# Softplus in a fused Mamba and FFN kernel: log1p through artanh with two quadratic factors instead of four, delta one tick sooner

**Trace summary.** The page is one execution under the profiler, slowest core; times in us unless marked ns, Lnnn a source line. Parts: engine busy times, 40 slices in busy tenths (PEclk is TensorE's granted clock), DMA queues, the critical chain, the costliest instruction groups (busy, mean ns, idle before and its releaser), DMA issues.

```text
span 5056.2 us, 60580 instructions
## 1 busy us (share of the span) xinstructions
PE 3824.9 (76%) x14592; PEld 2135.5 (42%) x14592; DVE 4588.6 (91%) x4781; ACT 2842.7 (56%) x6114; POOL 3676.9 (73%) x2189
## 2 busy tenths in 40 slices
PE   2346878778696877868778686877879688687888
PEld 0013535444353444535345353544535344353555
DVE  3999999999999999999999999999999999999961
ACT  4556556556555556555555655556655555655531
POOL 4777777777787777778777787777777777777731
PEclk7668989889898998989898898998989889898989
DMA  4544545444354444444454354454444454353522
GB/s 134 159 123 127 155 121 151 142 148 125 122 149 125 149 144 132 137 131 148 130 157 137 113 153 124 137 148 147 122 131 143 127 159 139 113 151 121 153 83 78
DMA packets 332318, 680.80 MB, mean 135 GB/s; under 512 B 86849, under 2 KB 88129, under 8 KB 331905
## 3 DMA queue, kind: packets, MB, share of 16 engines
q1 hardware_dynamic: 331904, 676.19, 44.5%
HBM read 583.58 MB, written 92.27 MB: 134 GB/s over the span
## 4 chain that ended last, share of the span: by engine, by line
PE 37%; DVE 34%; issue 11%; DMA 5%; ACT 5%; SPq 4%; POOL 3%; DVEq 1%; ACTq 0%; POOLq 0%
PE misc L458 32%; DVE dA L911 16%; DVE states L921 11%; PE y L458 4%; DMA dd_scratch<-dd 3%; POOL states L803 2%; SPq L390 2%; ACT dA L614 2%; DVE misc L961 2%; DMA gate_up_w<-gu_scratch 1%; DVE stats L878 1%; SPq L371 1%; DVE xc L895 1%; DVE zs L937 1%; POOL dd L822 1%
## 5 line engine op out<-in xcount | busy, mean ns | idle before, releaser
L803 POOL TENSOR_TENSOR states<-dd_rep,b_rep 128x1024 f32<-128x1024 f32 x1024 | 2412.5, 2370 | 606.8 <-PE y L458 604.6
L911 DVE TENSOR_TENSOR_SCAN dA<-dA,carry,states 128x512 f32<-128x512 f32 x2048 | 2592.7, 1277 | 68.4 <-ACT dA L614 62.0
L614 ACT ACTIVATE dA<-dd_rep,a_neg 128x512 f32<-128x512 f32 x2048 | 1333.7, 685 | 1299.6 <-DVE states L921 1247.4
L458 PE MATMUL misc<-xnT,gate_up_w 128*128 128x256 f32 x6144 | 1509.1, 404 | 240.5 <-DVE zs L937 72.5
L458 PEld LDWEIGHTS misc<-xnT,gate_up_w 128*128 128x128 f32 x6144 | 1221.2, 203 | 657.1 <-issue 216.7
L921 DVE TENSOR_TENSOR states<-dA,c_rep 128x1024 f32<-128x1024 f32 x1024 | 1233.5, 1205 | 0.0
L458 PE MATMUL y<-states,fold 128*32 128x512 f32 x4096 | 608.9, 720 | 695.6 <-DVE states L921 695.6
L458 PE MATMUL misc<-down_w,hid 128*128 128x512 f32 x1536 | 709.8, 616 | 46.8 <-DVE hid L943 46.8
L458 PE MATMUL misc<-x_in,in_w 128*128 128x512 f32 x1024 | 517.5, 633 | 100.2 <-ACT xnT L705 42.1
L830 POOL TENSOR_TENSOR hid<-hid,up_f 128x256 f32<-128x256 f32 x384 | 279.2, 727 | 430.5 <-DVE hid L943 430.3
L458 PEld LDWEIGHTS y<-states,fold 128*32 128x32 f32 x4096 | 119.4, 121 | 1056.5 <-issue 732.3
(11 more groups left out here) (58 smaller groups left out, 2780.6 us busy)
## 6 DMA issues: line engine op xcount, KB each, us to landing
dd_rep<-dd_scratch SPq DMA_DIRECT2D x4096, 64.0 KB, 2.0
gate_up_w<-gu_scratch SPq DMA_DIRECT2D x384, 512.0 KB, 4.0
dd_scratch<-dd SPq DMA_DIRECT2D x128, 512.0 KB, 5.2
b_rep<-bc_scratch SPq DMA_DIRECT2D x256, 128.0 KB, 2.8
c_rep<-bc_scratch SPq DMA_DIRECT2D x256, 128.0 KB, 3.2
x_in<-xT_dram SPq DMA_DIRECT2D x32, 512.0 KB, 5.7
res<-x_dram SPq DMA_DIRECT2D x16, 1024.0 KB, 5.5
out_dram<-xn SPq DMA_DIRECT2D x16, 1024.0 KB, 4.4
```

The costliest lines, as they stand in the source:

```text
L458: return nc.tensor.matmul(out_, lhsT, rhs, start=(k == 0), stop=(k == n - 1), skip_group_check=True)
L614: nc.scalar.activation(dA[:, k % 2, j, :], dd_rep[:, r, 0, :], ACT.Exp, scale=a_neg[:, hh, BLK * b + r, 2 * p + j:2 * p + j + 1]).then_inc ...
L803: nc.gpsimd.tensor_tensor(states[:, k % SLOTS, :, :], dd_rep[:, r, 1, :].unsqueeze(1).broadcast_to([P, 2, T]), b_rep[:, 2 * p:2 * p + 2, : ...
L911: last = nc.vector.tensor_tensor_scan(dA[:, k % 2, j, :], dA[:, k % 2, j, :], states[:, k % SLOTS, j, :], carry[:, hh, BLK * b + r, n1:n1 ...
```

**Old kernel.**

| | before |
|---|---|
| median of 3 runs | 5028.6 us (5027.16 to 5050.12) |
| profiled execution, its own time | 5058.36 us, span 5056.2 us, mean granted TensorE clock 0.877 |
| VectorE (DVE) busy | 4588.6 us, 91% |
| TensorE (PE) busy | 3824.9 us, 76% |
| GpSimd (POOL) busy | 3676.9 us, 73% |
| ScalarE (ACT) busy | 2842.7 us, 56% |
| chain that ended last | PE 37%, DVE 34%, issue 11%, DMA 5%, ACT 5%, SPq 4%, POOL 3% |

**Task.**

```python
x = L0_attn_x
x = _layernorm(x + mamba_pair(x))               # fwd on x[..., :256], the other on flip(x[..., 256:])
x = _layernorm(x + ffn(x))                      # silu(x wg^T) * (x wu^T), then wd; 512 -> 1536 -> 512

def _mamba(x, ...):
    ...
    delta = jax.nn.softplus(jnp.einsum('blr,dr->bld', dt, dt_w) + dt_b)   # the change acts here
    dA = jnp.exp(delta[..., None] * A)
    dBu = delta[..., None] * Bm[:, :, None, :] * xc[..., None]
    ...
    # h = h * dA_t + dBu_t over time, y = sum over 16 states of h * C
```

**Patch.** It replaces log1p(e) made of a product of four quadratic factors in e by 2 artanh(z) with z = e/(2+e). Since 1 + tanh((|v| + ln 2)/2) = 4/(2+e), ScalarE computes a Tanh beside the Exp, VectorE multiplies (tanh + 1) by e to get 4z, ScalarE squares it and makes two shifted squares of z^2, and VectorE multiplies two factors in. Terms and 4z stand at tick +1, squares and factors at +2; delta and du on GpSimd move from +4 to +3 and the store from +5 to +4. D_HOLD goes from 3 to 2, so banks are given out anew.

```diff
+HALF_LN2 = 0.34657359027997264
+ARTANH_FACTORS = [(0.26541634884938364, 0.3363764337467604, 0.07940321911693156), (1.0, -0.7712173288078682, 2.0019206195176094)]
+NF = len(ARTANH_FACTORS)
...
-D_HOLD = 3
+D_HOLD = 2
...
-                    if "front" in parts and k - 5 in D_TICK:
-                        save_dd(c, hh, D_TICK.index(k - 5))
+                    if "front" in parts and k - 4 in D_TICK:
+                        save_dd(c, hh, D_TICK.index(k - 4))
...
                     nc.scalar.activation(misc[:, j.bank, :], misc[:, j.bank, :], ACT.Abs, bias=dt_bs[:, qn, b:b + 1]
                                          ).then_inc(s_abs, 1)
...
+                    if b == 0:
+                        act.wait_ge(s_conv, 4 * un + 4)
+                    else:
+                        act.wait_ge(s_z, n)
+                    act.wait_ge(s_abs, n + 1)
+                    nc.scalar.activation(tmp4[:, 3, :], misc[:, j.bank, :], ACT.Tanh, bias=sq_bias[:, NF:NF + 1], scale=0.5)
+                    nc.scalar.activation(misc[:, j.bank, :], misc[:, j.bank, :], ACT.Exp, scale=-1.0).then_inc(s_exp, 1)
 
                 def softplus_squares(b):
...
-                    for k in range(NF):
-                        if b > 0 and k < NF - 1:
-                            act.wait_ge(s_fac, (NF - 1) * (n - 1) + k + 1)
-                        elif b > 0:
-                            freed(act, MiscJob(c, hh, f"D{b - 1}", CH))
-                        root = LOG1P_LEAD ** 0.5 if k == 0 else 1.0
-                        nc.scalar.activation(tmp4[:, k, :], misc[:, j.bank, :], ACT.Square, bias=sq_bias[:, k:k + 1],
+                    act.wait_ge(s_z, n + 1)
+                    if b > 0:
+                        freed(act, MiscJob(c, hh, f"D{b - 1}", CH))
+                    nc.scalar.activation(tmp4[:, 2, :], misc[:, j.bank, :], ACT.Square, scale=0.25).then_inc(s_zz, 1)
+                    act.wait_ge(s_zz, n + 1)
+                    for k, (root, _, _) in enumerate(ARTANH_FACTORS):
+                        nc.scalar.activation(tmp4[:, k, :], tmp4[:, 2, :], ACT.Square, bias=sq_bias[:, k:k + 1],
                                              scale=root).then_inc(s_sq, 1)
...
-                            if D_TICK[b] + 4 == k:
+                            if D_TICK[b] + 3 == k:
                                 delta_and_du(b)
...
-                def factor(b, k):
...
-                    nc.vector.scalar_tensor_tensor(dst, tmp4[:, k, :], b_, misc[:, j.bank, :], ALU.add, ALU.mult
-                                                   ).then_inc(s_freed[j.bank] if k == NF - 1 else s_fac, 1)
+                def four_z(b):
...
+                    dve.wait_ge(s_exp, n + 1)
+                    nc.vector.scalar_tensor_tensor(misc[:, j.bank, :], tmp4[:, 3, :], 1.0, misc[:, j.bank, :],
+                                                   ALU.add, ALU.mult).then_inc(s_z, 1)
+
+                def factors(b):
...
+                    dve.wait_ge(s_sq, NF * (n + 1))
+                    nc.vector.scalar_tensor_tensor(misc[:, j.bank, :], tmp4[:, 0, :], ARTANH_FACTORS[0][2],
+                                                   misc[:, j.bank, :], ALU.add, ALU.mult).then_inc(s_fac, 1)
+                    dve.wait_ge(s_fac, n + 1)
+                    nc.vector.scalar_tensor_tensor(dd[:, b % 2, 1, :], tmp4[:, 1, :], ARTANH_FACTORS[1][2],
+                                                   misc[:, j.bank, :], ALU.add, ALU.mult).then_inc(s_freed[j.bank], 1)
...
+                            if D_TICK[b] + 1 == k:
+                                four_z(b)
                             if D_TICK[b] + 2 == k:
-                                factor(b, 0)
-                                factor(b, 1)
-                            if D_TICK[b] + 3 == k:
-                                factor(b, 2)
-                                factor(b, 3)
+                                factors(b)
```

**Effect.** The edit saved 2.4% of the run time.

The changed kernel takes 4920.4 us (median of 4 runs, 4907.35 to 4925.68) against 5037.1 us for the kernel before (4 runs, 5027.16 to 5050.12): ratio 0.9764, 95% interval 0.9745 to 0.9784, so about 119 us faster. The profiled execution has a span of 4905.6 us against 5056.2 us.

What follows compares the result with a forecast made beforehand. It took VectorE to bound most of each half, with TensorE's gate and up products setting the pace in between. Terms 75 + 30 + 15 = 120 us, so 5029 - 120 = 4909 us, range 4855 to 4980.

Steps and rivals of the forecast that it cites:

- the removed pass: VectorE's softplus blocks: one of four passes per block goes, 512 instructions become 384, 87 us less, of which 75 us counted.
- the store of delta and du, one tick sooner: Sync engine's order: store moves ahead of the gate product's wait, ScalarE's 117.8 us wait should go, returning some 30 us.
- shorter holding of the three shared PSUM banks: Misc banks: held shorter, they ease TensorE's 103.5 us of waits for them; counted at 15 us.
- The three terms: Saved VectorE pass 75 us, earlier store 30 us and shorter bank holding 15 us, summed to 120 us.
- The way to a slower kernel: VectorE's new multiply beside ScalarE's terms: 128 blocks each stall 1.5 us, 192 us against 120 gained, 5100 us; slower 0.03.
- ScalarE gains nothing: ScalarE's softplus work: four squares of 692 ns become a tanh and three squares, count kept, so no gain.

**Why the prediction of the time was right, and two of its terms were not.**

The forecast was 4909 us (4855 to 4980), 120 us faster; measured was 4920.4 us against 5037.1 us, ratio 0.9764, about 119 us. The main cause is one VectorE pass less per softplus block on the engine that is busy for 91% of the span: with everything else of the change already in the kernel, the new arithmetic alone is worth 92 us (ratio 0.9946 without it, 0.9764 with it), and VectorE's busy time differs by 100.5 us between the two. The rest, 27 us when made alone, is less waiting of VectorE.

- The forecast counted the removed pass at 75 of its 87 us, as it lies mostly in VectorE's own stretch of the chain. The mechanism is right. The size depends on the rest: alone the arithmetic gave 58 us (ratio 0.9884), with the new banks and the sooner delta and store in place 92 us. The Trainium skill, in "Perfetto Trace Analysis", section "Identifying the Most-Contended Engine", says to optimize first the engine with the highest occupancy; this trace agrees, as VectorE at 91% gave back 58 to 92 us for the 88 to 100 us taken off it.
- It said that the store of delta and du, one tick sooner, stands ahead of the sync engine's wait for the gate product, so that ScalarE no longer waits for it, and that this returns some 30 us, since the scans wait 62.0 us for ScalarE's exponentials. The first half was seen rightly: in the changed kernel ScalarE's wait for the store is 1.7 us instead of 117.8. The worth of 30 us holds only with the old banks: there the sooner store took the kernel with the new arithmetic and the sooner delta from 0.9883 to 0.9810, 37 us. With the new banks it took it from 0.9771 to 0.9764, which the intervals don't tell apart. The path was another one too: with the new arithmetic alone, and the store still late, the scans' wait was already down to 34.4 us, and the sooner store took only 32.4 to 29.8 of it. Its 37 us came from VectorE's wait in the 4z step (42.2 to 15.2 us) and in the add for the down product (165.2 to 147.4). That the 30 us lie near the 37 is luck.
- It counted 15 us for shorter holding of the three shared PSUM banks, which was to ease TensorE's 103.5 us of waits for the softplus blocks. This step failed in the wait that it named and in its size. That wait is 92.0 us in the changed kernel, and it is the new banks that keep it there: with the new arithmetic and the old banks it was 14.5 us, with the new banks alone added 93.6. What the new holding does is to give other products other banks. The gate product of tick 24 no longer waits for VectorE's z step, the multiply that makes silu(z) (72.5 us of that wait before, 12.9 after), and the wait for the gate's silu step falls from 196.7 to 131.0 us. With the new arithmetic the new banks alone were worth 51 us (0.9884 to 0.9782); in the changed kernel, taking them back cost 23 us (0.9764 to 0.9810).
- The three terms were simply added, as if independent. They aren't: bank and store mend the same row of waits at different places. With the arithmetic alone, at the place looked at, the gate product of tick 24 started 0.13 us after the z step had emptied its bank, the store was issued 0.48 us after the product ended, ScalarE's Relu of the next softplus block waited 3.78 us for the store, VectorE 1.97 us for the exp, and its add later 4.06 us for the down product. Either an earlier product or a store ahead of it breaks the row: from the arithmetic alone the new banks gave 51 us, the sooner delta and store 37 us, and all of it 60 us, not 88. Put in one after another, arithmetic, banks, and delta with store gave 58, 51 and 9 us, where the forecast had 75, 15 and 30. That 120 met 119 is luck: the errors of the terms cancel.
- The way to a slower kernel was that the 4z step, in the same tick as ScalarE's terms, stalls VectorE by 1.5 us at each of 128 blocks, for 5100 us. The stall exists, 1.97 us at the place looked at, but at few blocks: with the arithmetic alone VectorE waited there 21 times, 41.3 us in all, of which 16.2 us are 4 waits in the first 82 us of the run. In the changed kernel only those first 4 are left, 14.7 us. The others came once in most chunks, where ScalarE was held by the store.
- It said that ScalarE gains nothing, which holds: 2842.7 to 2861.3 us busy, at 6114 instructions each. The Trainium skill, "ScalarE: Activation LUTs", section "Table sets: the hidden batching unit", puts exp and tanh in one table set; the trace agrees, with one table load of 1283 ns in the whole run before and after.

**What to carry to other kernels.**

On an engine that is over 90% busy, count busy time and idle time separately: a pass taken away pays in full only if the step that took its place doesn't wait, here 58 us alone against 92 us with the schedule mended. Two repairs of the same chain of waits don't add up (51 and 37 us alone, 60 together); follow the chain to its first late step, here a shared PSUM bank that a product got one step after another engine's late read, before giving a price to each. When a change alters how a static allocator counts, look at which job gets which buffer, not only at the wait of the job whose holding time was changed: here that wait rose from 14.5 to 93.6 us, and the kernel was 51 us faster.

**What was not expected of the hardware.**

With the old arithmetic and the new banks, delta and store, ScalarE's wait for the store fell from 117.8 to 4.5 us, and the kernel gained 27 us: most of that wait was off VectorE's path. GpSimd's delta one tick sooner, with the new arithmetic, the late store and the old banks, changed nothing that shows (0.9884 and 0.9883). Beyond that the engines' times were as before: scans 1277 to 1280 ns in the mean, VectorE's multiplies of the softplus blocks 675 to 689 ns in both forms of the arithmetic. A long wait of TensorE went with a lower clock behind it: the down product that had waited 4.96 us (new arithmetic, old banks), after products at a granted clock of 1.00, ran at a mean of 0.63, so partly at 1.2 and partly at 2.4 GHz, and its first 8 matmuls took 5.80 us; after a wait of 1.63 us (new banks) it ran at 1.00, which is 2.4 GHz, and the same 8 took 3.70 us. With the new arithmetic and the new banks, VectorE's idle time was 422.3, 432.4 and 409.7 us with delta and store late, the store alone late, and both sooner; the kernels' ratios (0.9782, 0.9771, 0.9764) don't tell these apart, and what moves them stays open.
